# Attention inside a graph network: three banks for the by-query scores, one for the weighed values

## The diff under test

The by-query scores take turns over three banks (G, A, B) from the eleventh unit on; the first ten units use A B A B E F C D A B, some of them banks that the projection has just left. The weighed values have bank F alone, where they had F and G, so that a group of four units waits for the evacuation of the group before it. One bank is cleared instead of two. The call for the fifth by-query pair moves ahead of the last mask, and the first set's y is turned after the last weighing.

```diff
-    UNITS = G * 2
+    UNITS, AHEAD = G * 2, 10
...
-    s1_b, s2_b = (banks["A"], banks["B"]), (banks["C"], banks["D"], banks["E"])
-    o_b, turn_b = (banks["F"], banks["G"]), banks["H"]
+    s2_b, o_b, turn_b = (banks["C"], banks["D"], banks["E"]), banks["F"], banks["H"]
...
     def query_bank(n):
-        return s2_b[n % 2] if n in (6, 7) else s1_b[n % 2]
+        if n < AHEAD:
+            return banks["ABABEFCDAB"[n]]
+        return banks["GAB"[(n - AHEAD) % 3]]
...
             if n < 2:
                 pe.wait_ge(att.x_pos_ready, 2 * SETS - STREAMS + n + 1)
-            elif n in (6, 7):
-                pe.wait_ge(proj.low_ready[1], SETS)
+            elif n < 4:
+                pe.wait_ge(top_ready, n - 1)
+            elif n < 8:
+                pe.wait_ge(proj.low_ready[1 if n > 5 else 0], SETS)
+            elif n < AHEAD:
+                pe.wait_ge(top_ready, n - 5)
+            elif n == AHEAD:
+                pe.wait_ge(proj.v_ready, SETS)
             else:
-                pe.wait_ge(top_ready, n - 3 if n in (8, 9) else n - 1)
+                pe.wait_ge(top_ready, n - 2)
...
             pe.wait_ge(spread_ready, m + 1)
-            if m == 0:
-                pe.wait_ge(proj.low_ready[0], SETS)
-            else:
+            if m > 0:
                 pe.wait_ge(probs_ready, m * UNITS - RING + 1)
...
             if n == 0:
-                pe.wait_ge(cleared, 2)
+                pe.wait_ge(cleared, 1)
...
             if pair == 0:
-                after(pe, oT_ready, go - 1)
+                after(pe, oT_ready, go)
...
-                inst = nc.tensor.matmul(o_b[go % 2][32 * j:32 * j + HD + 1, graph(pair)],
+                inst = nc.tensor.matmul(o_b[32 * j:32 * j + HD + 1, graph(pair)],
...
-            nc.scalar.activation(oT[go % 2][:], o_b[go % 2][:], ACT.Copy).then_inc(oT_ready, 1)
+            nc.scalar.activation(oT[go % 2][:], o_b[:], ACT.Copy).then_inc(oT_ready, 1)
...
-            dve.wait_ge(proj.low_ready[0], SETS)
-            dve.wait_ge(proj.v_ready, SETS)
-            for b in o_b:
-                nc.vector.memset(b[:], 0.0).then_inc(cleared, 1)
+            dve.wait_ge(top_ready, 6)
+            nc.vector.memset(o_b[:], 0.0).then_inc(cleared, 1)
...
             t.queries(6)
+            t.queries(8)
             p.mask(SETS - 1)
-            t.queries(8)
             t.turn_top(0)
...
-                if n == HEAD + 8:
+                if n == ALL_UNITS:
                     f.turn_y(0)
```

More of the change, by code:

```diff
@@ L1337, in attend @@
     parts = Parts()
-    parts.sync = sync
+    parts.sync, parts.AHEAD = sync, AHEAD
     parts.tensor, parts.scalar, parts.vector, parts.UNITS = tensor, scalar, vector, UNITS
@@ L1699, in write_engines @@
     ALL_UNITS = SETS * UNITS
-    AHEAD = 10
+    AHEAD = attn.AHEAD
     HEAD = ALL_UNITS - AHEAD + 1
```

## The program it belongs to

```python
qkv = x @ Wqkv.T + bqkv                                   # 128 nodes, 128 features, 8 heads of 16
scores = jnp.einsum('bhqd,bhkd->bhqk', q * scale, k)
scores = jnp.where(allowed[:, None], scores, -jnp.inf)    # allowed: adj, its transpose, the diagonal
attn = jax.nn.softmax(scores, axis=-1)
ctx = jnp.einsum('bhqk,bhkd->bhqd', attn, v)
attn_out = ctx.transpose(0, 2, 1, 3).reshape(B, N, DIM) @ Wo.T + bo
x = _layernorm(x + attn_out, ln1_g, ln1_b)                # the "first y" comes from here
ff = jax.nn.relu(x @ W1.T + b1) @ W2.T + b2
x = _layernorm(x + ff, ln2_g, ln2_b)
```

## The kernel as it stood

| | |
|---|---|
| time, median of 3 | 269.76 us (268.71 to 269.99) |
| profiled execution | 269.84 us |
| its span, slowest core (core 1) | 268.1 us (all cores 261.7 to 268.1) |
| busy TensorE / VectorE / ScalarE / GpSimd | 216.3 / 201.2 / 142.0 / 85.4 us |
| chain that ended last, VectorE / TensorE | 38% / 31% |
| the maxima's share of that chain (L1300) | 4% |
| granted TensorE clock on core 1, 162 to 177 us | 0.50 |
| the same, 180 to 212 us | 1.00 |
| the same, 218 to 222 us | 0.50 |

### Profiler output for the unedited kernel

One profiled execution on the slowest core, in us unless ns is written; L12 is line 12 of the kernel. 1 busy time (PEld: TensorE's weight loads), 2 busy tenths in 40 slices (PEclk: granted clock), 3 DMA queues, 4 the chain that ended last, 5 costly groups with the idle time before them and its releaser, 6 DMA issues.

```text
span 268.1 us, 6325 instructions; the slowest of 8 cores (261.7 to 268.1 us)
## 1 busy us (share of the span) xinstructions
PE 216.3 (81%) x2484; PEld 140.9 (53%) x2484; DVE 201.2 (75%) x586; ACT 142.0 (53%) x299; POOL 85.4 (32%) x87
## 2 busy tenths in 40 slices
PE   5598988989989586788799976896799959966780
PEld 1344544555435365576665654565567728653670
DVE  1789999998998966878999875446552475899983
ACT  3047565766556638888787662455445524512230
POOL 3202243523587511122113009700000133672641
PEclk9689999999999979999999995569999968997997
DMA  6960000000000000000001312000000000001111
GB/s 131 252 235 1 2 0 0 2 1 2 1 0 0 2 0 0 1 4 1 0 0 46 94 47 56 2 5 2 5 2 6 2 0 1 0 2 39 38 42 40
DMA packets 4254, 7.17 MB, mean 27 GB/s; under 512 B 640, under 2 KB 2432, under 8 KB 4096
## 3 DMA queue, kind: packets, MB, share of 16 engines
q1 hardware_dynamic: 4224, 6.76, 8.8%
HBM read 4.14 MB, written 1.05 MB: 19 GB/s over the span
## 4 chain that ended last, share of the span: by engine, by line
DVE 38%; PE 31%; issue 13%; ACT 9%; POOL 4%; DMA 3%; DVEq 1%; POOLq 0%; SPq 0%; ACTq 0%
DVE attn_top L1300 4%; DVE ffn_xo L1606 3%; DVE norm_z L156 3%; DMA wt_gru_pack<-in_gru_pack 3%; DVE gru_split L484 3%; DVE gru_rn L527 3%; DVE gru_state L557 3%; PE bankA L1160 2%; ACT att_probs L756 2%; DVE gru_kept L552 2%; PE bankA L1170 2%; DVE gru_split L482 2%; PE bankC L1170 2%; DVE norm_stats L121 1%; PE bankH L1267 1%
## 5 line engine op out<-in xcount | busy, mean ns | idle before, releaser
L145 POOL TENSOR_TENSOR norm_rstd<-norm_vareps,minus_half 128x4 f32<-128x4 f32 x16 | 16.7, 1046 | 54.6 <-DVE norm_vareps L131 54.6
L1300 DVE TENSOR_REDUCE attn_top<-bankA 128x4 f32<-128x512 f32 x15 | 10.3, 689 | 14.5 <-PE bankB L1170 14.4
L145 POOL TENSOR_TENSOR ffn_norm_rstd<-ffn_norm_vareps,minus_half 128x4 f32<-128x4 f32 x4 | 4.6, 1143 | 46.9 <-DVE ffn_norm_vareps L131 46.9
L121 DVE BATCH_NORM_STATS2 norm_stats<-x_sb 128x6 f32<-128x128 f32 x64 | 13.9, 279 | 4.7 <-DMA x_sb<-in_x 4.4
L574 POOL TENSOR_TENSOR gru_zh<-gru_z,gru_state 128x512 f32<-128x512 f32 x8 | 10.2, 1270 | 21.1 <-ACT gru_z L455 21.1
L1170 PE MATMUL bankB<-k,q 32*128 32x128 f16 x180 | 15.1, 239 | 0.0
L1170 PE MATMUL bankA<-k,q 32*128 32x128 f16 x180 | 15.0, 239 | 0.0
L156 DVE TENSOR_SCALAR norm_z<-x_sb,norm_mv,norm_rstd 128x128 f32<-128x128 f32 x48 | 14.4, 363 | 0.3 <-POOL norm_rstd L145 0.3
L1170 PEld LDWEIGHTS bankA<-k,q 32*128 32x128 f16 x180 | 12.1, 93 | 0.9 <-issue 0.9
L1606 DVE SCALAR_TENSOR_TENSOR ffn_xo<-ffn_centred,ffn_rstd,ffn_lifted 128x128 f32<-128x128 f32 x16 | 11.5, 774 | 1.2 <-DVE ffn_centred L1593 1.2
L1170 PEld LDWEIGHTS bankB<-k,q 32*128 32x128 f16 x180 | 12.2, 94 | 0.0
(11 more groups left out here) (370 smaller groups left out, 808.7 us busy)
## 6 DMA issues: line engine op xcount, KB each, us to landing
pack<-in_pack SPq DMA_DIRECT2D x1, 1030.5 KB, 11.1
x_sb<-in_x SPq DMA_DIRECT2D x4, 256.0 KB, 9.7
adj<-in_adj SPq DMA_DIRECT2D x4, 256.0 KB, 9.9
attn_turned<-barred SPq DMA_DIRECT2D x8, 96.0 KB, 2.1
out<-ffn_xo SPq DMA_DIRECT2D x3, 256.0 KB, 2.3
wt_gru_pack<-in_gru_pack SPq DMA_DIRECT2D x1, 579.0 KB, 8.4
attn_turned<-barred SPq DMA_DIRECT2D x8, 64.0 KB, 2.2
row_pack<-in_row_pack SPq DMA_DIRECT2D x1, 384.0 KB, 11.4
```

The source lines that it names most:

```text
L121: nc.vector.bn_stats(norm.stats[i % 2][:, g, :], x[:, graph(g)])
L145: nc.gpsimd.tensor_tensor(norm.rstd[s][:], norm.vareps[s][:], w["minus_half"][:], ALU.pow).then_inc(norm.rstd_ready, 1)
L1300: nc.vector.reduce_max(top[m][:, pair, 4 * half:4 * half + 4], by_graph(query_bank(n)[:]), AX.X).then_inc(top_ready, 1)
```

## Measured

New time over old: 0.9701, so faster.

The kernel takes 261.38 us (median of 4 runs, 260.25 to 262.04) where the kernel before took 269.28 us beside it: a ratio of 0.9701, 95% interval 0.9651 to 0.9751, 7.9 us less. The forecast was 264.8 us, 5 us less; the time lies at the lower edge of its range, and the gain is over half as large again as the sum.

What follows compares the result with a forecast made beforehand. The prediction took the score loop to be bound by a TensorE-VectorE handshake over two banks; gains of 3.7, 1.2, 1 and 0.1 us, less 1 us, made about 5 us, giving 264.8 us, range 261.3 to 268.2.

Steps and rivals of the forecast that it cites:

- the sum: Whole kernel: the forecast's terms added up to a gain of about 5 us.
- The period of the loop: Loop over score units: a pair falls from 2.82 us to a mean near 2.45; 3.7 us over ten pairs.
- The clock: Slowest core, at 0.50 from 162 to 177 us: a denser TensorE wins full clock back sooner, 1 us.
- The start: First ten units over eight banks: third and fourth pairs skip maxima waits, loop's first pair awaits one; about 1.2 us.
- The debit for the head copies: Between two pairs of exponentials: a faster loop runs into ScalarE's 2.18 us of head copies; 1 us taken back.
- The single output bank: Weighed values: one bank costs nothing; evacuation ends about 1.7 us after a pair's scores, next weighing some 0.6 us later.
- The moved y: After the last weighing: turning the first y there fills TensorE's 1.90 us wait, off the path; 0.1 us.

## Afterwards

### Why the prediction was right in its main mechanism and too small in its sum

Core times and periods below are means over the eight cores, read from one traced execution of each kernel. VectorE reduces each of a core's 32 score units to its row maxima, here called its maximum, and TensorE works on pairs of units; the loop holds the 11th to the 32nd. Half clock is a granted clock of 1.2 GHz, full clock 2.4 GHz.

**The main cause.** Most of the 7.9 us comes from one wait: a pair of by-query score units no longer waits for both row maxima of the pair before, but for the first of them alone. With that one wait put back, on the same three banks, the kernel took 267.03 us instead of 261.38 (before: 268.63 in the same comparison). With nothing but the loop's part of the change it took 264.23 us. The start of the attention, its first ten units on other banks, adds 1 to 1.5 us: with it put back as it was, the kernel took 262.29 us.

**The period of the loop: right, its sum too small.** Forecast was that at full clock a pair falls from 2.82 to about 2.25 us, or 2.7 with a turning back, 3.7 us over ten pairs. Plain pairs came to 2.24 us, and those with a turning back to 2.68 in the mean, though two of these four were as slow as before. From the 17th to the 31st maximum the loop gained 2.62 us (21.23 to 18.61). The three pairs ahead of these, from the 11th maximum, are two plain ones and one across a set boundary; the same three kinds at full clock later in the loop fell from 2.82 + 2.82 + 4.04 to 2.24 + 2.24 + 3.41 us, 1.8 us less. Taken over to the first three, an estimate, that makes 4.4 us. The forecast had counted a turning back in every second pair, also in the first three, and nothing extra at a set boundary.

**The clock: right in its sign, too small.** One microsecond was counted for an earlier return to full clock. Before, TensorE was at half clock for 12.4 us from 140 to 195 us, after for 3.4 us. At half clock the pairs of the long wait are 3.80 us apart, against 2.82 at full clock. The three pairs from the 11th to the 17th maximum took 11.84 us before, 2.16 us above the 9.68 us of such pairs at full clock. In the changed kernel the first two of them took 2.98 and 2.60 us, together 1.1 us above full clock, so about 1.1 us came back with the clock; what the third of them lost is told below at the head copies. The pair ahead of them, up to the 11th maximum, took 2.82 us before where the clock was full and up to 3.80 us where it was half, 3.51 in the mean; after, 2.21 us on seven of the eight cores and 2.34 in the mean. Of its 1.17 us, 0.61 is the shorter wait and about 0.56 the clock. Together the clock gave about 1.6 us, an estimate from the traces; no run isolates it.

Both the wait and the start bear on the clock: with the long wait put back TensorE was at half clock for 10.7 us, with the start put back for 7.7 us. What in TensorE's work the clock answered to these runs don't settle: core 7 of the changed kernel kept full clock through 3 us in which TensorE was busy for only 1.62 us.

The Trainium skill, page "TensorE: Matmul & The Clock Gate", section "A second HAM failure mode: psum-queue depth-cycling", tells of a kernel that cycles through PSUM banks and idles briefly between its groups of matmuls, often enough that the clock swings between its levels. The kernel before agrees: no wait of TensorE from 148 to 200 us was over 2.0 us on any core, and yet every core fell to 1.2 GHz there, for 6.8 us or more.

**The start: mis-sized, and one of its steps misread.** It was put at 1.2 us: the third and fourth pairs without a wait, spread over eight banks, and the loop's first pair waiting for one maximum. The first ten units use six banks, and the fourth pair had no wait for maxima before either: its first maximum follows that of the third pair by 1.2 us in both kernels. The stretch from the third to the 11th maximum fell from 10.18 to 8.02 us, 2.16 us. The third pair gave 0.72 us of it, the fifth, called earlier, 0.27, and the loop's first pair 1.17, of which 0.61 is its wait. So the start itself came to 1.6 us; the rest of the stretch is the clock above.

**The debit for the head copies: wrong in its reason.** 1 us was taken back because ScalarE's 2.18 us of head copies would stop a faster loop. On core 7 after, the copies run from 167.09 us and the next exponential starts at 169.40 us, right behind the scores that it reads, which end at 169.33; TensorE's waits for exponentials come to 0.2 us there, and to 0.5 at most on any core. Yet the pair beside the copies did lose time: it took 4.09 us, where the pair across the next set boundary, with no copies beside it, took 3.41. On core 7 TensorE pauses there:

```profile
167.03 0.89 issue
```

The profile shows nothing that this pause waited for, and five of the eight cores have one there, of 0.17 to 0.89 us. With the first ten units put back no core has it, though the copies stand beside the same pair, which then takes 3.59 us. So the copies alone are not the cause, and the cause stays open.

**The single output bank: right.** It was said to cost nothing. The kernel with one output bank and the old wait has the loop of before to 0.15 us over seven pairs, and in the changed kernel TensorE shows no wait for that bank's evacuation.

**The moved y: open.** The first normalised input of the feed-forward part, y, is turned after the last weighing instead of before it; this was put at 0.1 us. With it moved back alone the kernel took 259.97 us, no slower than 261.38. The traced executions show an end that is 0.7 us shorter with the move, with less time at half clock there, and the times don't confirm it. That end makes 0.9 us of the 8 us between the two traces and was not in the sum.

| part of the sum, us | forecast | read from the traces |
|---|---|---|
| one maximum less to wait for, ten pairs of the loop | 3.7 | 4.4 |
| earlier return to full clock | 1.0 | 1.6 |
| start: third and fifth pairs, wait of the loop's first pair | 1.2 | 1.6 |
| pair beside the head copies | -1.0 | -0.7 |
| end, with the moved y | 0.1 | 0.9 |

The sum was about 5; the traces lie 8.0 us apart, 0.2 of them outside these parts. The forecast fell short in every term. The mechanism of the largest one held, the debit came near its size by another cause, and the end's share is unsettled.

### What to carry to other kernels

Where an engine works on pairs and a consumer frees the buffers one at a time, an odd buffer more lets the next pair start after the first of two reads; here the third bank turned a wait of 1.29 us into one of 0.69 us. The Trainium skill, page "Perfetto Trace Analysis", section "Matmuls", says that "Independent matmul groups should rotate through different PSUM banks so the ACT/DVE evacuation of one overlaps the next group's matmuls"; these runs agree, and in them the semaphore's count has to move with the bank: three banks with the old count took 267.03 us, with the new one 261.38. Before a bank is taken from a ring, look when its evacuation ends and when its next writer comes: on core 7 of the changed kernel one evacuation ends at 174.09 us and the next weighing starts at 174.68, so the second bank was not needed.

### What the runs showed of the hardware that was not expected

TensorE's clock fell in the kernel before without any long pause: no wait of TensorE from 148 to 200 us was over 2.0 us, yet core 7 was granted 0.65 from 159 to 162 us, with 1.96 of 3 us busy, and 0.50 in the next 3 us. It then stayed at 0.50 through stretches in which TensorE was busy for 2.39 to 3.00 of 3 us. In the changed kernel core 7 kept 1.00 from 159 to 165 us at 2.18 and 2.34 of 3 us, and also in the next 3 us at 1.62. With the long wait alone put back, 0.6 us per pair, the time at half clock was 10.7 us instead of 3.4. The cores of one run differ in it: 6.8 to 17.1 us before, 0 to 6.8 us after.

At half clock this loop is not twice as slow: bound by the wait for both maxima, its plain pairs are 3.80 us apart at half clock and 2.82 at full clock.

The faster loop brought pauses of TensorE for which the profile shows no cause. From 155 to 220 us they come to 1.1 us a core in the changed kernel (0.2 to 2.2) and to 0.1 in the kernel before. Some stand in the middle of a run of matmuls: the longest on core 7, 0.89 us, lies between the 7th and the 8th of 16. Their cause is open.
